# New order of all engines in the narrow attentions of a six-stage decoder

## The chip, the cores and the metric

The kernel runs on all 8 NeuronCores of one Trainium2 chip. The batch of 64 sequences is split, 8 to a core; the cores exchange nothing. The time is the device time of the slowest core in microseconds (us).

## The reference, cut to what matters

A decoder of two layers works on x of shape 64 x 128 x 128 (batch, tokens, channels), in fp32. Each of the six stages normalises x, computes and adds its result to x:

```
x = x + L0_attn(layernorm(x))                 # causal self attention, 16 heads of 8 channels
x = x + L0_xattn(layernorm(x), ctx, ctx)      # cross attention, 16 heads of 64, 77 context rows
x = x + L0_ffn(layernorm(x))                  # 8 experts, the best two of each token
x = x + L1_attn(layernorm(x))                 # self attention with relative position bias
x = x + L1_xattn(layernorm(x), ctx, ctx, mask)# cross attention, 16 heads of 8, mask 128 x 77
x = x + L1_ffn(layernorm(x))                  # 16 gated columns, one chosen for each token
```

The three stages with heads of 8 channels are the narrow attentions: self0, self1 and cross1. Each computes, for each sequence and head, softmax(q k^T + bias) v, then the output projection.

## The kernel before

**Stages and steps.** A core holds its 8 sequences as four pairs. A stage is a phase (0 to 5); pair p of phase f has its front in step 4f + p, so that the phases follow each other with an overlap of a few steps. The program is a loop over steps -1 to 25, each in four quarters r = 0 to 3. In each quarter every engine takes its share of each active phase; where two phases are active, `write_quarter` takes one part of each in turn (a part ends at `yield`). There is no scheduler: the order in which an engine's instructions stand in the program is the order in which it runs them, and counting semaphores hold one back until its inputs are there.

**The narrow chain.** `NarrowChain` holds self0 alone (phase 0, steps -1 to 5), and self1 and cross1 one behind the other (phases 3 and 4, steps 11 to 21). In step t a chain works on four pairs at once: `upcoming` (t + 1), whose x is normalised and transposed; `front` (t), whose q, k and v are projected; `middle` (t - 1), whose scores are made; `back` (t - 2), whose attention is finished. So self0 has a back in steps 2 to 5, the second chain in steps 14 to 21. cross0 (WideAttention) is active in steps 3 to 9, the expert mixture in 7 to 13, and the gated columns from step 19. In steps 1, 2 and 14 to 18 a narrow chain is alone.

**A pair's scores.** They are worked in four chunks (0 and 1: the two halves of the heads of the first sequence; 2 and 3 of the second), each 128 x 8 x 128, or 128 x 8 x 77 in cross1. A chunk passes: `multiply_scores` (TensorE, L414), `add_bias_to_scores` (VectorE, L554), `find_max` (VectorE, L560), `subtract_max` (GpSimd, L348), `exp_scores` (ScalarE, L478), `transpose_probs` (TensorE, L425, one set of two banks for all chunks), `copy_probsT` (ScalarE, L484, two buffers), `weigh_values` (TensorE, L441). A column of ones among the values gives the sums. Behind every second chunk come `copy_sumsT` (ScalarE, L490), `transpose_sums` (TensorE, L450) and `divide_by_sums` (VectorE, L567 and L570). The last pair of self0 and of cross1 is lean: its scores use one set of banks, one chunk in each quarter.

**Before and behind the scores.** `normalise` (VectorE, L139), `transpose_xn`, `copy_xnT` (L522), `project_qk` (L380 and L386), `copy_qk` (L499 and L502), `project_v` (L393), `copy_v` (L515). A pair ends with `transpose_heads` (L463), `copy_headsT` (L528), `project_out` (TensorE, L469) and `add_output` (VectorE, L578), which adds to x. `add_bias` (GpSimd, L356) adds the output bias to x.

**What stands around the chain.** At the start of each step VectorE runs `take_stats(step + 1)` (L120, L124) ahead of the phases, and GpSimd runs `find_rstd(step + 1)` (L129, L132), which waits for it:

```
if r == 0 and step + 1 < slots:
    core.find_rstd(pool, step + 1)
if (step, r) == (3, 0):
    cross0.setup_gpsimd(pool)      # memset of cross0's k_wide, L823
```

The waits that matter here:

```
exp_scores(chunk):    shifted_ready  >= 4 * n + chunk + 1
copy_probsT(chunk):   probsT_psum    >= 4 * n + chunk + 1
weigh_values(chunk):  probsT_ready   >= 4 * n + chunk + 1
transpose_probs(chunk): probs_ready  >= 4 * n + chunk + 1, probsT_ready >= 4 * n + chunk
transpose_heads:      heads_ready    >= 2 * n + 2
```

Of the kernel before, what the change touches and what calls it, by code (L numbers as in the profile page):

```python
# [581 lines left out]
class NarrowChain:  # L582
# [13 lines left out]
            upcoming.load_context(sync, upcoming_pair)  # L596

    def gpsimd(self, pool, t, r):
        (front, front_pair), (middle, middle_pair) = self.owner(t), self.owner(t - 1)
        if r == 1 and front:  # L600
            front.add_bias(pool, front_pair)
        if middle:
            middle.subtract_max(pool, middle_pair, r)

    def tensor(self, pe, t, r):
        (front, front_pair), (upcoming, upcoming_pair) = self.owner(t), self.owner(t + 1)
        (middle, middle_pair), (back, back_pair) = self.owner(t - 1), self.owner(t - 2)
        if middle and middle_pair in middle.lean_pairs:
            middle.multiply_scores(pe, middle_pair, [r])
            yield True  # L610
        elif middle and r % 2 == 0:
            middle.multiply_scores(pe, middle_pair, [r, r + 1])
# [12 lines left out]
        if r == 1:  # L625
            if back:
                back.transpose_probs(pe, back_pair, 3)
                yield True
                back.weigh_values(pe, back_pair, 2)
# [4 lines left out]
        if r == 2:  # L634
            if back:
                back.weigh_values(pe, back_pair, 3)
                yield True
            if middle:
                middle.transpose_probs(pe, middle_pair, 0)
                yield True  # L640
            if back:
                if not middle:

                    yield True
                back.transpose_sums(pe, back_pair, 1)
                yield True
            if upcoming:
                upcoming.transpose_xn(pe, upcoming_pair)
                yield True
        if r == 3:  # L650
            if middle:
                middle.transpose_probs(pe, middle_pair, 1)
                yield True
            if back:
                back.transpose_heads(pe, back_pair)
                yield True
            if middle:
                middle.weigh_values(pe, middle_pair, 0)
                yield True
            if back:  # L660
                back.project_out(pe, back_pair)
                yield True

    def scalar(self, act, t, r):
        (front, front_pair), (upcoming, upcoming_pair) = self.owner(t), self.owner(t + 1)
        (middle, middle_pair), (back, back_pair) = self.owner(t - 1), self.owner(t - 2)
        if r == 0 and back:
            back.exp_scores(act, back_pair, 3)
            yield True
            back.copy_sumsT(act, back_pair, 0)  # L670
            yield True
            back.copy_probsT(act, back_pair, 2)
            yield True
        if r == 1:
            if front:
                front.copy_qk(act, front_pair)
                yield True
            if back:
                back.copy_probsT(act, back_pair, 3)
                yield True  # L680
            if middle:
                middle.exp_scores(act, middle_pair, 0)
                yield True
        if r == 2:
            if front:
                front.copy_v(act, front_pair)
                yield True
            if back:
                back.copy_sumsT(act, back_pair, 1)
                yield True  # L690
            if middle:
                middle.exp_scores(act, middle_pair, 1)
                yield True
                middle.copy_probsT(act, middle_pair, 0)
                yield True
            if upcoming:
                upcoming.copy_xnT(act, upcoming_pair)
                yield True
        if r == 3:
            if middle:  # L700
                middle.exp_scores(act, middle_pair, 2)
                yield True
                middle.copy_probsT(act, middle_pair, 1)
                yield True
            if back:
                back.copy_headsT(act, back_pair)
                yield True

    def vector(self, dve, t, r):
        (front, front_pair), (upcoming, upcoming_pair) = self.owner(t), self.owner(t + 1)  # L710
        (middle, middle_pair), (back, back_pair) = self.owner(t - 1), self.owner(t - 2)
        if middle and middle_pair in middle.lean_pairs:
            middle.add_bias_to_scores(dve, middle_pair, r)
            yield True
        elif middle and r % 2 == 0:
            middle.add_bias_to_scores(dve, middle_pair, r)
            yield True
            middle.add_bias_to_scores(dve, middle_pair, r + 1)
            yield True
        if r == 0 and back:  # L720
            if not middle:

                yield True
            back.divide_by_sums(dve, back_pair, 0)
            yield True
        if middle:
            middle.find_max(dve, middle_pair, r)
            yield True
        if r == 2 and back:
            back.divide_by_sums(dve, back_pair, 1)  # L730
            yield True
        if r == 1 and upcoming:
            upcoming.normalise(dve, upcoming_pair)
            yield True
        if r == 3 and back:
            if not middle:

                yield True
            back.add_output(dve, back_pair)
            yield True  # L740


class WideAttention:
# [1529 lines left out]
```

## Time and profile before

| | |
|---|---|
| time, median of 3 runs | 469.15 us (467.18 to 469.16) |
| the profiled execution's own time | 467.88 us |
| its span on the slowest core | 466.0 us (the 8 cores: 458.0 to 466.0) |
| TensorE matmuls busy | 387.8 us (83%) |
| VectorE busy | 318.1 us (68%) |
| ScalarE busy | 226.1 us (49%) |
| GpSimd busy | 197.5 us (42%) |
| TensorE's granted clock, mean | 0.925 |
| DMA | 28 GB/s in the mean |

The span is the time from the first to the last instruction of a core; the device time lies 1.9 us above it here. A busy share is a mean over stages that have different limits. PE is TensorE, PEld its loading of weights, DVE VectorE, ACT ScalarE, POOL GpSimd. The granted clock is given as a share of 2.4 GHz.

### The profile page before, as it was taken

The page shows a single profiled execution, that of the slowest core. Times are in us where ns is not written, and L with a number is a line of the kernel's source. Part 1 is how long each engine was busy: PE and PEld are TensorE (multiplying, and loading weights), DVE is VectorE, ACT ScalarE, POOL GpSimd, SP SyncE. Part 2 cuts the span into 40 slices and gives each one's busy share as a digit, 9 for nine tenths or more (in the row PEclk, how much of TensorE's full clock was granted, in tenths as well). Part 3 has the DMA queues.
Part 4 walks back from the last instruction along what each step waited for, and adds up shares of the span by engine and source line. Part 5 has one row for each costly group of instructions (what it writes and reads, how often), then busy time and mean ns, then how long its engine had stood idle before and what let it go on. Part 6 is the DMA issues. An engine that isn't in the chain of part 4 may idle for free.

```text
span 466.0 us, 8832 instructions; the slowest of 8 cores (458.0 to 466.0 us)
## 1 busy us (share of the span) xinstructions
PE 387.8 (83%) x3329; PEld 309.5 (66%) x3329; DVE 318.1 (68%) x744; ACT 226.1 (49%) x377; POOL 197.5 (42%) x242
## 2 busy tenths in 40 slices
PE   2757877979999998889999979586867888898785
PEld 1335456658898987779999978354545665566464
DVE  2778566756886876846677745977758766464786
ACT  3357651542534555442223222457647777656432
POOL 3446792332322464211435232737446445344432
PEclk9899896988999999999999989959888999758999
DMA  6500000000360000110388400000000000000001
GB/s 127 161 1 1 2 1 0 1 7 1 113 168 1 1 1 2 32 31 1 77 92 92 92 0 2 1 0 8 8 2 8 7 2 1 1 2 0 1 11 37
DMA packets 13206, 12.83 MB, mean 28 GB/s; under 512 B 4219, under 2 KB 11563, under 8 KB 12780
## 3 DMA queue, kind: packets, MB, share of 16 engines
q1 hardware_dynamic: 13164, 12.26, 13.1%
q8 instruction: 27, 0.44, 0.4%
q14 instruction: 15, 0.12, 0.1%
HBM read 9.64 MB, written 2.62 MB: 26 GB/s over the span
## 4 chain that ended last, share of the span: by engine, by line
PE 58%; DVE 17%; ACT 8%; issue 8%; POOL 6%; DMA 1%; SPq 1%; POOLq 0%; DVEq 0%; ACTq 0%
PE banks L1279 6%; PE banks L425 5%; PE banks L414 5%; PE banks L957 3%; PE banks L1264 3%; PE banks L1265 3%; PE banks L1266 3%; PE banks L441 3%; PE banks L993 3%; ACT narrow_b_k_wide L502 3%; POOL narrow_b_scores L348 2%; DVE narrow_b_scores L554 2%; PE banks L968 2%; PE banks L935 2%; POOL narrow_a_scores L348 2%
## 5 line engine op out<-in xcount | busy, mean ns | idle before, releaser
L348 POOL TENSOR_TENSOR narrow_b_scores<-narrow_b_scores,narrow_b_row_max 128x1024 f32<-128x1024 f32 (+1 forms) x32 | 49.7, 1559 | 45.0 <-DVE narrow_b_row_max L560 45.0
L425 PE MATMUL banks<-ident,narrow_b_scores 128*128 128x128 f32 (+1 forms) x256 | 41.3, 314 | 13.1 <-ACT narrow_b_probsT L484 11.5
L1324 ACT ACTIVATE moe_gate<-banks 128x512 f32<-128x512 f32 x32 | 19.1, 597 | 62.1 <-PE banks L1266 62.0
L425 PEld LDWEIGHTS banks<-ident,narrow_b_scores 128*128 128x128 f32 (+1 forms) x256 | 33.4, 166 | 22.0 <-issue 18.2
L883 POOL TENSOR_TENSOR cross_probs<-cross_exps,cross_inv_sums 128x616 f32<-128x616 f32 x16 | 19.5, 1219 | 64.3 <-DVE cross_inv_sums L1150 64.3
L348 POOL TENSOR_TENSOR narrow_a_scores<-narrow_a_scores,narrow_a_row_max 128x1024 f32<-128x1024 f32 x16 | 30.3, 1900 | 32.9 <-DVE narrow_a_row_max L560 32.9
L1390 DVE TENSOR_TENSOR moe_hidden<-moe_gate,banks 128x512 f32<-128x512 f32 x32 | 22.0, 686 | 25.4 <-ACT moe_gate L1324 25.1
L484 ACT COPY narrow_b_probsT<-banks 128x1024 f32<-128x1024 f32 (+1 forms) x32 | 32.2, 1005 | 14.2 <-PE banks L425 14.2
L478 ACT ACTIVATE narrow_b_scores<-narrow_b_scores 128x1024 f32<-128x1024 f32 (+1 forms) x32 | 28.7, 897 | 15.1 <-POOL narrow_b_scores L348 15.0
L1279 PE MATMUL banks<-moe_wd,moe_hidden 128*128 128x128 f32 x256 | 34.7, 279 | 0.8 <-DVE moe_hidden L1390 0.5
L1279 PEld LDWEIGHTS banks<-moe_wd,moe_hidden 128*128 128x128 f32 x256 | 31.6, 194 | 1.6 <-issue 0.8
L560 DVE TENSOR_REDUCE narrow_b_row_max<-narrow_b_scores 128x8 f32<-128x1024 f32 (+1 forms) x32 | 31.2, 996 | 0.0
L1049 ACT ACTIVATE cross_exps<-cross_shifted 128x616 f32<-128x616 f32 x16 | 11.5, 717 | 35.1 <-DVE cross_shifted L1117 35.1
L578 DVE TENSOR_TENSOR x_all<-banks,x_all 128x256 f32<-128x256 f32 x12 | 5.1, 424 | 31.6 <-PE banks L469 31.6
L441 PE MATMUL banks<-narrow_b_probsT,narrow_b_v 128*32 128x128 f32 (+1 forms) x512 | 24.4, 317 | 0.4 <-ACT narrow_b_probsT L484 0.4
L1111 DVE TENSOR_REDUCE cross_row_max<-banks 128x4 f32<-128x308 f32 x32 | 14.9, 475 | 13.6 <-PE banks L957 13.5
L478 ACT ACTIVATE narrow_a_scores<-narrow_a_scores 128x1024 f32<-128x1024 f32 x16 | 17.0, 1064 | 14.5 <-POOL narrow_a_scores L348 14.5
L441 PEld LDWEIGHTS banks<-narrow_b_probsT,narrow_b_v 128*32 128x32 f32 (+1 forms) x512 | 14.0, 123 | 14.5 <-issue 10.8
L554 DVE TENSOR_TENSOR narrow_a_scores<-banks,self_mask 128x1024 f32<-128x1024 f32 x16 | 19.0, 1217 | 6.4 <-PE banks L414 6.4
L1500 POOL TENSOR_TENSOR moe_two_summed<-moe_weighted 128x256 f32<-128x256 f32 x12 | 8.8, 737 | 33.7 <-DVE moe_weighted L1374 33.7
L484 ACT COPY narrow_a_probsT<-banks 128x1024 f32<-128x1024 f32 x16 | 16.2, 1011 | 13.6 <-PE banks L425 13.6
L957 PE MATMUL banks<-cross_k_wide,cross_q 128*128 128x154 f32 x128 | 22.6, 305 | 0.0
(277 smaller groups left out, 1136.2 us busy)
## 6 DMA issues: line engine op xcount, KB each, us to landing
bias_lines<-self_line SPq DMA_DIRECT2D x1, 2048.0 KB, 23.9
moe_gate_raw<-in_moe_gate SPq DMA_DIRECT2D x1, 1024.0 KB, 5.6
moe_up_raw<-in_moe_up SPq DMA_DIRECT2D x1, 1024.0 KB, 9.5
moe_wd<-in_moe_down SPq DMA_DIRECT2D x1, 1024.0 KB, 11.8
self_bias<-bias_lines SPq DMA_DIRECT2D x1, 1024.0 KB, 7.5
x_all<-in_x SPq DMA_DIRECT2D x4, 128.0 KB, 5.4
self_w<-in_self_w SPq DMA_DIRECT2D x2, 256.0 KB, 3.1
cross_w_raw<-in_cross_wq SPq DMA_DIRECT2D x1, 512.0 KB, 7.5
```

The costliest lines, as they stand in the source:

```text
L348: pool.tensor_tensor(scores, scores, self.buf.row_max[:, chunk, :].unsqueeze(2).to_broadcast([TOK, 8, self.KL]), ALU.subtract).then_inc(se ...
L414: last = pe.matmul(bank, self.buf.q[rows, p % 2, u * TOK:(u + 1) * TOK], self.buf.k_wide[rows, p % 2, u, :, 0:self.KP], start=True, stop=True)
L425: last = pe.transpose(self.banks_probsT[0:self.KL, h * TOK:(h + 1) * TOK], self.buf.scores[:, chunk, h, 0:self.KL], self.core.ident[:, :])
L441: last = pe.matmul(self.bank_pv[32 * j:32 * j + 32, half * TOK:(half + 1) * TOK], self.buf.v[0:self.KL, n % 3, u, QUADS * half + j, odd, : ...
L478: act.activation(probs, probs, ACT.Exp).then_inc(self.s.probs_ready, 1)
L484: act.copy(self.buf.probsT[0:self.KL, chunk % 2, :], self.banks_probsT[0:self.KL, :]).then_inc(self.s.probsT_ready, 1)
L554: dve.tensor_tensor(self.buf.scores[:, chunk, :, 0:self.KL], self.banks_of(p, chunk)[:, :, 0:self.KL], bias, ALU.add).then_inc(self.s.bias ...
L560: dve.tensor_reduce(self.buf.row_max[:, chunk, :], self.buf.scores[:, chunk, :, 0:self.KL], AX.X, ALU.max).then_inc(self.s.max_ready, 1)
L883: pool.tensor_tensor(self.probs[:, r % 2, :, :], self.exps[:, r % 2, :, :], self.inv_sums[:, r % 2, :].unsqueeze(2).to_broadcast([TOK, 8, ...
L957: last = pe.matmul(self.banks_score[:, 4 * b + 2 * n:4 * b + 2 * n + 2, 0:CTX], self.q[:, par, tile, u * TOK:(u + 1) * TOK], self.k_wide[: ...
L1279: last = pe.matmul(self.bank_down[m % 2][:, at:at + C], self.hidden[:, e % 2, f, u * TOK:(u + 1) * TOK], self.wd[:, e * F_TILES + f, :], s ...
L1390: dve.tensor_tensor(self.hidden[:, e % 2, :, :], self.gate[:, e % 2, :, :], self.bank_up[e % 2].rearrange("p (f t) -> p f t", f=self.F_TILES),
```

## The change

Only `NarrowChain` is changed: the order of the parts in `gpsimd`, `tensor`, `scalar` and `vector`. No instruction is added or taken away, and no wait is changed. For each pair:

- GpSimd: the subtractions of chunks 0 and 1 stand in quarters 1 and 2 in place of 0 and 1; those of chunks 2 and 3 and the bias addition stand in quarter 0 of the next step.
- TensorE: both scores products of a pair that isn't lean stand in quarters 0 and 1 (before 0 and 2). `weigh_values(0)` goes from quarter 3 to quarter 0 of the next step; `weigh_values(2)` and (3) stand together in quarter 2. `transpose_xn` goes ahead of `transpose_probs(0)`, `transpose_heads` ahead of `transpose_probs(1)`, `transpose_sums(0)` from quarter 0 to 1.
- ScalarE: `copy_probsT(1)` goes from quarter 3 to the start of the next step; `copy_headsT` ahead of `exp_scores(2)`; `copy_xnT` ahead of `exp_scores(1)`; `copy_v` from quarter 2 to quarter 1.
- VectorE: bias and maxima of the chunks in the order b0 b1 m0, b2 m1, m2 b3, m3; `divide_by_sums(0)` goes to quarter 1, behind `find_max(1)`.

The diff, cut to its core:

```diff
     def gpsimd(self, pool, t, r):
...
-        if r == 1 and front:
-            front.add_bias(pool, front_pair)
-        if middle:
-            middle.subtract_max(pool, middle_pair, r)
+        if r == 0:
+            if back:
+                back.subtract_max(pool, back_pair, 2)
+            if back:
+                back.add_bias(pool, back_pair)
+            if back:
+                back.subtract_max(pool, back_pair, 3)
+        if r == 1:
+            if middle:
+                middle.subtract_max(pool, middle_pair, 0)
+        if r == 2:
+            if middle:
+                middle.subtract_max(pool, middle_pair, 1)

     def tensor(self, pe, t, r):
...
         if r == 0:
...
+            if middle and not lean:
+                middle.multiply_scores(pe, middle_pair, [0, 1])
+                yield True
+            if back:
+                back.weigh_values(pe, back_pair, 0)
+                yield True
             if back:
                 back.weigh_values(pe, back_pair, 1)
                 yield True
+            if back:
                 back.transpose_probs(pe, back_pair, 2)
                 yield True
-                back.transpose_sums(pe, back_pair, 0)
-                yield True
             if front:
                 front.project_qk(pe, front_pair)
                 yield True
         if r == 1:
...
+            if middle and not lean:
+                middle.multiply_scores(pe, middle_pair, [2, 3])
+                yield True
+            if back:
+                back.transpose_sums(pe, back_pair, 0)
+                yield True
             if back:
                 back.transpose_probs(pe, back_pair, 3)
                 yield True
...
         if r == 3:
...
+            if back:
+                back.transpose_heads(pe, back_pair)
+                yield True
             if middle:
                 middle.transpose_probs(pe, middle_pair, 1)
-                yield True
-            if back:
-                back.transpose_heads(pe, back_pair)
-                yield True
-            if middle:
-                middle.weigh_values(pe, middle_pair, 0)
                 yield True

     def scalar(self, act, t, r):
...
+        if r == 0:
+            if back:
+                back.copy_probsT(act, back_pair, 1)
+                yield True
+            if back:
+                back.exp_scores(act, back_pair, 3)
+                yield True
...
         if r == 3:
+            if back:
+                back.copy_headsT(act, back_pair)
+                yield True
             if middle:
                 middle.exp_scores(act, middle_pair, 2)
-                yield True
-                middle.copy_probsT(act, middle_pair, 1)
-                yield True
-            if back:
-                back.copy_headsT(act, back_pair)
                 yield True
```

## Rows read from the trace of the kernel before

**Rows 1.** The page, part 4: the chain that ended last, by engine.

```profile
PE 58%; DVE 17%; ACT 8%; issue 8%; POOL 6%; DMA 1%; SPq 1%; POOLq 0%; DVEq 0%; ACTq 0%
```

**Rows 2.** Timeline, `project_out`: start us, us, engine, line, operation [idle before <-releaser].

```profile
48.02 1.22 PE L469 MATMUL banks<-self_w,narrow_a_heads_outT 128*128 128x128 f32 x4 [2.44 <-ACT narrow_a_heads_outT L528]
66.64 0.71 PE L469 MATMUL banks<-self_w,narrow_a_heads_outT 128*128 128x128 f32 x4 [2.29 <-ACT narrow_a_heads_outT L528]
...
326.63 0.71 PE L469 MATMUL banks<-self_w,narrow_b_heads_outT 128*128 128x128 f32 x4 [2.73 <-ACT narrow_b_heads_outT L528]
344.64 1.07 PE L469 MATMUL banks<-self_w,narrow_b_heads_outT 128*128 128x128 f32 x4 [2.59 <-ACT narrow_b_heads_outT L528]
362.16 0.71 PE L469 MATMUL banks<-self_w,narrow_b_heads_outT 128*128 128x128 f32 x4 [0.48 <-ACT narrow_b_heads_outT L528]
375.10 0.71 PE L469 MATMUL banks<-self_w,narrow_b_heads_outT 128*128 128x128 f32 x4 [0.86 <-ACT narrow_b_heads_outT L528]
...
401.09 0.71 PE L469 MATMUL banks<-cross_w,narrow_b_heads_outT 128*128 128x128 f32 x4 [0.99 <-ACT narrow_b_heads_outT L528]
423.29 0.72 PE L469 MATMUL banks<-cross_w,narrow_b_heads_outT 128*128 128x128 f32 x4
```

**Rows 3.** Timeline of steps 15 and 16, all engines.

```profile
332.07 0.59 PE L386 MATMUL banks<-narrow_b_xnT,self_w 128*128 128x256 f32 x2
...
334.59 1.70 DVE L139 TENSOR_SCALAR narrow_b_xn<-x_all,moments,rstd 128x128 f32<-128x128 f32 x2
...
335.69 1.14 PE L414 MATMUL banks<-narrow_b_k_wide,narrow_b_q 32*128 32x512 f32 x8
...
336.87 2.36 DVE L554 TENSOR_TENSOR narrow_b_scores<-banks,self_bias 128x1024 f32<-128x1024 f32 x2 [0.58 <-PE banks L414]
...
340.43 3.75 POOL L348 TENSOR_TENSOR narrow_b_scores<-narrow_b_scores,narrow_b_row_max 128x1024 f32<-128x1024 f32 x2 [2.37 <-DVE narrow_b_row_max L560]
...
342.36 1.06 ACT L478 ACTIVATE narrow_b_scores<-narrow_b_scores 128x1024 f32<-128x1024 f32 x1 [2.03 <-POOL narrow_b_scores L348]
343.32 0.99 ACT L484 COPY narrow_b_probsT<-banks 128x1024 f32<-128x1024 f32 x1
...
345.75 0.42 DVE L578 TENSOR_TENSOR x_all<-banks,x_all 128x256 f32<-128x256 f32 x1 [3.79 <-PE banks L469]
...
347.33 0.70 POOL L132 TENSOR_TENSOR rstd<-var_eps,minus_half 128x2 f32<-128x2 f32 x1
...
348.49 1.09 PE L425 MATMUL banks<-ident,narrow_b_scores 128*128 128x128 f32 x8
...
350.32 0.29 DVE L570 TENSOR_TENSOR narrow_b_heads_out<-banks,narrow_b_inv_sum 128x128 f32<-128x128 f32 x1
350.53 2.33 DVE L560 TENSOR_REDUCE narrow_b_row_max<-narrow_b_scores 128x8 f32<-128x1024 f32 x2
```

**Rows 4.** Busy time by window (PE, PEld, DVE, ACT, POOL), PEclk the granted clock.

```profile
344.60:347.70 3.10, 3.06 (x16) 1.34 (x18) 1.16 (x5) 0.94 (x1) 0.57 (x2) 0.54 0.03 5
...
405.00:408.00 3.00, 3.00 (x15) 2.46 (x14) 0.57 (x3) 2.18 (x3) 0.00 (x0) 0.50 0.00 0
```

**Rows 5.** The normalisation's pieces, min/median/max ns of one.

```profile
L139 DVE TENSOR_SCALAR narrow_b_xn<-x_all,moments,rstd x16: 340/766/1017, 253.9 to 381.0; 128x128 f32<-128x128 f32 x16
```

**Rows 6.** Timeline of steps 18 and 19, chunks 77 wide.

```profile
384.83 2.41 POOL L348 TENSOR_TENSOR narrow_b_scores<-narrow_b_scores,narrow_b_row_max 128x616 f32<-128x616 f32 x2 [1.98 <-DVE narrow_b_row_max L560]
...
389.92 1.47 DVE L554 TENSOR_TENSOR narrow_b_scores<-banks,cross_mask 128x616 f32<-128x616 f32 x2
```

**Rows 7.** Timeline, ScalarE in step 21.

```profile
424.00 1.28 ACT L1797 ACT_TABLE_LOAD   x1
...
427.80 1.00 ACT L484 COPY narrow_b_probsT<-banks 77x1024 f32<-77x1024 f32 x1
```

**Rows 8.** Timeline, GpSimd in step 3.

```profile
51.49 4.24 POOL L823 MEMSET cross_k_wide<- 128x4928 f32 x1
```

More of the change, by code:

```diff
@@ L634, in tensor @@
         if r == 2:
+            if lean:
+                middle.multiply_scores(pe, middle_pair, [r])
+                yield True
+            if back:
+                back.weigh_values(pe, back_pair, 2)
+                yield True
             if back:
                 back.weigh_values(pe, back_pair, 3)
+                yield True
+            if upcoming:
+                upcoming.transpose_xn(pe, upcoming_pair)
                 yield True
@@ L657, in tensor @@
             if middle:
-                middle.weigh_values(pe, middle_pair, 0)
+                middle.transpose_probs(pe, middle_pair, 1)
                 yield True
@@ L666, in scalar @@
         (middle, middle_pair), (back, back_pair) = self.owner(t - 1), self.owner(t - 2)
[L667 to L673, printed above, removed]
+        if r == 0:
+            if back:
+                back.copy_probsT(act, back_pair, 1)
+                yield True
+            if back:
+                back.exp_scores(act, back_pair, 3)
+                yield True
+            if back:
+                back.copy_sumsT(act, back_pair, 0)
+                yield True
+            if back:
+                back.copy_probsT(act, back_pair, 2)
+                yield True
         if r == 1:
@@ L680, in scalar @@
                 yield True
+            if front:
+                front.copy_v(act, front_pair)
+                yield True
             if middle:
@@ L711, in vector @@
         (middle, middle_pair), (back, back_pair) = self.owner(t - 1), self.owner(t - 2)
[L712 to L720, printed above, removed]
+        lean = middle and middle_pair in middle.lean_pairs
@@ new lines, in vector @@
+        if r == 0:
+            if lean:
+                middle.add_bias_to_scores(dve, middle_pair, r)
+                yield True
+                middle.find_max(dve, middle_pair, r)
+                yield True
+            if middle and not lean:
+                middle.add_bias_to_scores(dve, middle_pair, 0)
+                yield True
+            if middle and not lean:
+                middle.add_bias_to_scores(dve, middle_pair, 1)
+                yield True
+            if middle and not lean:
+                middle.find_max(dve, middle_pair, 0)
+                yield True
@@ L721, in vector @@
+        if r == 1:
+            if lean:
+                middle.add_bias_to_scores(dve, middle_pair, r)
+                yield True
+                middle.find_max(dve, middle_pair, r)
+                yield True
+            if middle and not lean:
+                middle.add_bias_to_scores(dve, middle_pair, 2)
+                yield True
+            if middle and not lean:
+                middle.find_max(dve, middle_pair, 1)
+                yield True
             if not middle:
                 yield True
-            back.divide_by_sums(dve, back_pair, 0)
@@ L725, in vector @@
[L725 to L735, printed above, removed]
+            if back:
+                back.divide_by_sums(dve, back_pair, 0)
+                yield True
+            if upcoming:
+                upcoming.normalise(dve, upcoming_pair)
+                yield True
@@ new lines, in vector @@
+        if r == 2:
+            if lean:
+                middle.add_bias_to_scores(dve, middle_pair, r)
+                yield True
+                middle.find_max(dve, middle_pair, r)
+                yield True
+            if middle and not lean:
+                middle.find_max(dve, middle_pair, 2)
+                yield True
+            if middle and not lean:
+                middle.add_bias_to_scores(dve, middle_pair, 3)
+                yield True
+            if back:
+                back.divide_by_sums(dve, back_pair, 1)
+                yield True
@@ L736, in vector @@
+        if r == 3:
+            if lean:
+                middle.add_bias_to_scores(dve, middle_pair, r)
+                yield True
+                middle.find_max(dve, middle_pair, r)
+                yield True
+            if middle and not lean:
+                middle.find_max(dve, middle_pair, 3)
+                yield True
             if not middle:
                 yield True
-            back.add_output(dve, back_pair)
-            yield True
+            if back:
+                back.add_output(dve, back_pair)
+                yield True
```

34 lines of the change are left out of this document (15 added, 19 removed).

## The prediction

> **What bounds the kernel now.** I read the page first. The chain that ended last runs over TensorE for 58% of the span and over VectorE, ScalarE, GpSimd and issue gaps for the rest [rows 1]. No engine is the bound everywhere, so the change has to be priced step by step.
>
> Next I read the chain of waits and the timeline through the steps in which the narrow attentions run alone (14 to 18). I call P the end of `project_out`, the last TensorE work of a step; [rows 2] have it for steps 2, 3, 14 to 17, 19 and 20 as start plus duration: 49.24, 67.35, 327.34, 345.71, 362.87, 375.81, 401.80, 424.01. A step so takes 18.1 us in self0 (2 to 3), 18.4 (15), 17.2 (16), 12.9 (17; the same again for 18), and 12.9 to 13.0 for 19. The reader is to see that the step is a closed loop, no engine being busy all of it. It begins behind P: the `L578` addition and the statistics on VectorE; scores, values, transpose and `project_qk` on TensorE; `copy_qk`; `project_v`; scores 2 and 3; their bias and maxima; and then GpSimd's subtraction of chunk 2 at 340.43, its exponential, `copy_probsT` of chunk 1, `copy_headsT` and `project_out` [rows 3]. The last four follow each other because in ScalarE's queue `copy_headsT` stands behind `exp_scores(2)` and `copy_probsT(1)`.
>
> **What the change takes out.** Chunk 2's subtraction (340.43 to the exponential at 342.36: 1.93), the exponential (0.96 until the copy starts) and the copy of chunk 1 (0.99) no longer stand between `divide_by_sums(1)` and `project_out`: 3.9 us off the end of each step. Scores 2 and 3 no longer wait for `copy_qk` and `project_v`: from `project_qk`'s end (332.66) to the scores' start (335.69) that is another 3.0 us. Taken alone this is a large gain.
>
> **What it puts in their place.** GpSimd's queue is in order. `find_rstd(step + 1)` stands ahead of the phases in quarter 0, and it waits for `take_stats(step + 1)`, which stands on VectorE behind `add_output` of the step before. Chunk 2's subtraction is now behind it. So it can't start before the rstd instruction ends: 347.33 + 0.70 = 348.03, that is P + 2.3 [rows 3]. Queued behind that waiting instruction: subtractions 2 and 3, the bias addition, both new subtractions; for them wait `exp_scores(2)`, behind that in ScalarE's queue `copy_probsT(1)`, and for that `weigh_values(1)`, behind which stand `transpose_probs(2)`, `project_qk` and, new, scores 2 and 3. A self step from P, all from [rows 3]:
> - rstd 2.3; subtraction 1.9: 4.2; exponential 1.0: 5.2; copy of chunk 1 1.0: 6.2
> - `weigh_values(1)` 0.6 (an estimate: 16 matmuls against the 8 of the transpose, which take 1.1; it lies below that): 6.8; `transpose_probs(2)` 1.0: 7.8; `project_qk` 0.9 (two products that overlap, each in two pieces, the second's row 0.59 long; between 0.6 and 1.2): 8.7; scores 1.1: 9.8
> - VectorE, in its new order: bias 2 1.1, maximum 1.1, division 0.5 (0.4 to 0.6, below a maximum), normalisation 1.7, maximum 1.1, bias 3 1.1, division 0.5: 7.3, so 17.1
> - `transpose_heads` 0.4, `transpose_probs(1)` 1.0, `project_out` 0.7: P' = 19.2.
>
> The moved `weigh_values(0)` lies in the new idle time of TensorE and costs nothing there; without that cover it costs its 0.6. The moved bias addition of GpSimd (0.7) stands behind subtraction 2 and delays only subtraction 3, which ends at 6.8 and whose exponential (7.8) is followed by the copy of chunk 2 at 7.8 to 8.8, late by nothing that counts here.
>
> **The clock.** TensorE is now idle from about P + 1.7 to P + 6.2. Before, it stood idle for 2.6 us ahead of `project_out` at 344.64 [rows 2], and the stretch behind it ran at a granted clock of 0.54, the lower level of 1.2 GHz, for 3.1 us [rows 4]. Half of 3.1 us is 1.5. In the new order it falls on the values, transpose and projections behind the 4.5 us of idle time, all on the path: self step 20.7. Bounds: 0 if the clock stays up, 3 if the low stretch lasts twice as long.
>
> The price of the normalisation also has two ends. Two pieces take 1.70 while GpSimd subtracts, and one alone as little as 0.34 [rows 3, 5]. In the new order they meet subtraction 1, so I take 1.7; unhindered, 0.7, the step is 1.0 shorter. The Trainium skill (SBUF — State Buffer, section "Who interferes with whom") has an exclusive lock here, one side blocking for the whole instruction: by it the normalisation ends 1.9 + 0.4 after the maximum, 0.1 later than my 0.5 + 1.7. The trace's pairing of 0.34 and 1.70 fits it.
>
> **The sum over steps.** Subtraction of a 77-wide chunk takes 1.2, bias 0.75 [rows 6]; exponential, maximum and division I take as 0.7, 0.7, 0.5, scaled from the 128-wide ones.
> - Step 15: 20.7 for 18.4: +2.3. Step 16, the keys narrower (0.2 less): 20.4 for 17.2: +3.2.
> - Step 17: chunks at the back 128 wide, in the middle 77 wide. Scores end at 9.3; VectorE 3.4 to the normalisation's end, and then TensorE's two transposes and the sums' (1.8), division 0.5, 2.2 to P': 17.2, with the clock 18.7, for 12.9: +5.8.
> - Steps 18 and 19: subtraction and exponential 1.0 shorter, 0.2 less in the normalisation: 17.5 for 12.9 and 13.0: +4.6 and +4.5.
> - Step 14: its entry has no addition to wait for, and chunk 2's maximum comes a bias earlier: 326.8 for 327.3: -0.5.
> - Step 20, shared with the columns: before, TensorE is busy all through, 22.2 us. It has some 3 us of work before the copy of chunk 1 at P + 5.2: a hole of +2.
> - Step 21: `exp_scores(3)` now comes behind the columns' first Gelu and before their next. Each change of function costs a table load of 1.28 [rows 7]: two more. The copy of chunk 2 started at 427.80, P + 3.8; now 5.2, load and Gelu 1.75, load and exponential 2.0, load and Gelu 1.9, sums 0.3 = P + 11.1: +7. Lower bound 3.5 (the two loads hidden, and 1.2 of the chain).
> - self0: step 3 has, behind rstd and ahead of subtraction 2, the memset of 128 x 4928, 4.24 on the trace and 3.8 on the path before [rows 8]: 20.7 + 3.7 = 24.4 for 18.1: +6.3. Step 2 begins with no addition to wait for: +1.5. Steps 4 and 5 share TensorE with cross0: transpose 2 comes 4 us later, and VectorE's projections no longer stand behind the division for about 2: +2 each.
>
> Sum: 2.3 + 3.2 + 5.8 + 4.6 + 4.5 - 0.5 + 2 + 7 = 28.9, and self0 11.8: 40.7. The profiled execution took 467.88 us, its span being 466.0; the median of the runs shown is 469.15, 1.3 above. 467.9 + 40.7 = 508.6; I say 508.
>
> **The rivals.**
> 1. The holes are filled where another phase runs. Then steps 4, 5, 20, 21 cost nothing: 40.7 - 13 = 27.7, 496. If step 20 also loses part of its long slow stretch (a granted clock of 0.50 with TensorE never idle in the row from 405 [rows 4]; a third of 22.2 is 7), 488. For it: TensorE is the chain there. Against: an in-order queue can't pass the waiting `weigh_values(1)`.
> 2. The clock stays low. The same row shows a busy TensorE that did not regain 2.4 GHz. If `transpose_heads`, transpose 1 and `project_out` are slow too, each of about ten steps costs 2 more: 528. The Trainium skill (TensorE: Matmul & The Clock Gate, section "Part 1: The HAM clock gate") says that activity releases the throttle; by that rule this rival drops out and 508 stands. The row from 405 speaks against the rule, the return after 347.7 for it.
> 3. Faster: subtraction 2 isn't held. If the statistics are ready early enough for it to start right behind subtraction 1, at about P - 3, the values, transpose 2 and scores follow P directly, scores 2 and 3 end at about P + 5 in place of 9.8, and the self step is 14.5 (3.9 saved), a 77-wide one some 12.5 (0.4 saved): over three or four self steps and the others about -18, 450. It decides at the point where the subtraction starts: P - 0.1 makes a self step equal (20.7 - 18.4 = 2.3 earlier), P - 2.3 a 77-wide one. For it: 3.9 + 3.0 us really leave the old path. Against: the addition's row at 345.75 comes before the statistics on the same queue.
> 4. No change: the two sides cancel, 468. It needs the clock price gone and the subtraction at about P.
>
> **How the numbers follow.** The forecast 0.55 (own range 498 to 518); rival 1 0.22; rival 2 0.14; rival 3 0.05; rival 4 0.04. The range takes in rival 1's 488 and most of rival 2: 486 to 526. Faster by over 0.5% (about what a measurement of this kernel can tell from no change) 0.05, within 0.5% 0.02, slower 0.93; the other half of rival 4 is slower by a little.
>
> **What would show it.** In the profile after: in steps 15 to 19 subtraction 2 starts right behind `L132`, 2.3 after P; the intervals between the ends of `L469` are near 20.7, 20.4, 18.7, 17.5, 17.5; TensorE waits for `narrow_b_probsT` (`L484`) at `L441` for 4 us a step and runs at half clock after it; VectorE stands idle before the bias of chunk 2; two more table loads near the end. The prediction is wrong if the subtraction starts before P, if the low clock is missing or lasts, or if shared steps grow by nothing.

## The result, and the profile after

The changed kernel takes 510.64 us (median of 4 runs), the kernel before 469.15: a ratio of 1.0893, 95% interval 1.0843 to 1.0943. The forecast was 508. The profiled execution took 510.21 us, its slowest core, number 7, has a span of 508.4; the other seven lie at 502.5 to 505.0. In one of the four runs (537.53 us) the cores of one die ran at a lower granted clock; such runs enter no ratio here, nor the time of the kernel with added transposes.

The rows that answer to [rows 2]: `project_out` in the timeline of the changed kernel's slowest core (start us, us).

```profile
50.15 0.61 PE L469 MATMUL banks<-self_w,narrow_a_heads_outT 128*128 128x128 f32 x4
75.86 0.61 PE L469 MATMUL banks<-self_w,narrow_a_heads_outT 128*128 128x128 f32 x4
...
337.10 0.61 PE L469 MATMUL banks<-self_w,narrow_b_heads_outT 128*128 128x128 f32 x4
357.69 0.61 PE L469 MATMUL banks<-self_w,narrow_b_heads_outT 128*128 128x128 f32 x4
379.60 1.06 PE L469 MATMUL banks<-self_w,narrow_b_heads_outT 128*128 128x128 f32 x4
398.78 0.61 PE L469 MATMUL banks<-self_w,narrow_b_heads_outT 128*128 128x128 f32 x4
415.97 0.61 PE L469 MATMUL banks<-cross_w,narrow_b_heads_outT 128*128 128x128 f32 x4
433.39 0.61 PE L469 MATMUL banks<-cross_w,narrow_b_heads_outT 128*128 128x128 f32 x4
458.52 1.06 PE L469 MATMUL banks<-cross_w,narrow_b_heads_outT 128*128 128x128 f32 x4
478.08 0.71 PE L469 MATMUL banks<-cross_w,narrow_b_heads_outT 128*128 128x128 f32 x4
```

The ends (start plus duration) give the length of each step:

| step | before | predicted | after |
|---|---|---|---|
| 3 | 18.1 | 24.4 | 25.7 |
| 4 | 28.6 | 30.6 | 28.8 |
| 5 | 25.8 | 27.8 | 29.6 |
| P of step 14 | 327.3 | 338.6 | 337.7 |
| 15 | 18.4 | 20.7 | 20.6 |
| 16 | 17.2 | 20.4 | 22.4 |
| 17 | 12.9 | 18.7 | 18.7 |
| 18 | 12.9 | 17.5 | 17.2 |
| 19 | 13.1 | 17.5 | 17.4 |
| 20 | 22.2 | 24.2 | 25.6 |
| 21 | 12.4 | 19.4 | 19.2 |
| behind step 21 | 29.6 | 29.6 | 29.6 |

The loss lies in the steps that have a back pair, and only in them; what follows step 21 is as long as before. The table has the slowest core of each kernel. The other seven cores of the changed kernel have the same steps within 0.7 us, but for step 16, which is 20.2 to 20.5 us there, and step 3, which is 24.6 or 24.7 on four of them. The kernel before differs more from core to core: step 15 takes 16.4 to 19.0 us in it, step 20 takes 15.5 to 22.2.

Why a step is longer is seen in step 15, by the timeline of the changed kernel, which answers to [rows 3] (in brackets the idle time ahead of the instruction, and what ended it).

```profile
339.33 0.70 POOL L132 TENSOR_TENSOR rstd<-var_eps,minus_half 128x2 f32<-128x2 f32 x1
339.99 1.90 POOL L348 TENSOR_TENSOR narrow_b_scores<-narrow_b_scores,narrow_b_row_max 128x1024 f32<-128x1024 f32 x1
...
341.93 1.06 ACT L478 ACTIVATE narrow_b_scores<-narrow_b_scores 128x1024 f32<-128x1024 f32 x1 [5.12 <-POOL narrow_b_scores L348]
...
342.89 0.99 ACT L484 COPY narrow_b_probsT<-banks 128x1024 f32<-128x1024 f32 x1
...
343.94 1.08 PE L441 MATMUL banks<-narrow_b_probsT,narrow_b_v 128*32 128x128 f32 x16 [4.58 <-ACT narrow_b_probsT L484]
...
344.95 1.97 PE L425 MATMUL banks<-ident,narrow_b_scores 128*128 128x128 f32 x8
...
347.90 1.14 PE L414 MATMUL banks<-narrow_b_k_wide,narrow_b_q 32*128 32x512 f32 x8
...
349.07 1.22 DVE L554 TENSOR_TENSOR narrow_b_scores<-banks,self_bias 128x1024 f32<-128x1024 f32 x1 [6.73 <-PE banks L414]
...
351.50 1.90 POOL L348 TENSOR_TENSOR narrow_b_scores<-narrow_b_scores,narrow_b_row_max 128x1024 f32<-128x1024 f32 x1 [5.22 <-DVE narrow_b_row_max L560]
...
351.83 1.91 DVE L139 TENSOR_SCALAR narrow_b_xn<-x_all,moments,rstd 128x128 f32<-128x128 f32 x2
```

P of step 14 is 337.71. Subtraction 2 starts 2.3 us behind it, in the very moment in which the rstd instruction lets go; ScalarE, TensorE, VectorE and then GpSimd again follow in single file, each idle for 4.6 to 6.7 us until its turn. The transpose at 344.95 takes 1.97 us where it took 1.09 [rows 3]: TensorE has its low clock, as the windows show (PE, PEld, DVE, ACT, POOL busy; then the clock).

```profile
338.30:341.30 3.00, 1.06 (x24) 0.38 (x16) 2.97 (x7) 0.00 (x0) 2.16 (x3) 1.00 0.03 5
343.90:347.40 3.50, 3.46 (x27) 2.93 (x28) 0.00 (x0) 1.77 (x3) 2.38 (x2) 0.53 0.00 0
```

### The profile page after: what moved, and what is told of

Same layout as the page of the kernel before. It is cut to its first block, busy times and chain, and to the rows that moved or that the text cites. A ratio compares the mean times of both kernels' runs of the same rounds, so it can differ in the third digit from the quotient of the medians.

```text
span 508.4 us, 8834 instructions; the slowest of 8 cores (502.5 to 508.4 us)
## 1 busy us (share of the span) xinstructions
PE 399.1 (78%) x3329; PEld 321.9 (63%) x3329; DVE 316.8 (62%) x744; ACT 231.3 (45%) x379; POOL 197.3 (39%) x242
## 4 chain that ended last, share of the span: by engine, by line
PE 56%; DVE 20%; issue 8%; ACT 8%; POOL 7%; DMA 1%; SPq 0%; POOLq 0%; DVEq 0%; ACTq 0%
PE banks L425 8%; PE banks L1345 6%; PE banks L441 4%; PE banks L414 4%; PE banks L1330 3%; PE banks L1331 3%; PE banks L1332 3%; PE banks L1023 2%; PE banks L1059 2%; POOL narrow_b_scores L348 2%; ACT narrow_b_probsT L484 2%; PE banks L1048 2%; PE banks L1034 2%; PE banks L1001 2%; DVE narrow_a_row_max L560 2%
## 5 line engine op out<-in xcount | busy, mean ns | idle before, releaser
L425 PE MATMUL banks<-ident,narrow_b_scores 128*128 128x128 f32 (+1 forms) x256 | 47.0, 345 | 1.2 <-ACT narrow_b_probsT L484 1.2
L478 ACT ACTIVATE narrow_b_scores<-narrow_b_scores 128x1024 f32<-128x1024 f32 (+1 forms) x32 | 28.6, 895 | 42.5 <-POOL narrow_b_scores L348 42.4
L441 PE MATMUL banks<-narrow_b_probsT,narrow_b_v 128*32 128x128 f32 (+1 forms) x512 | 23.2, 319 | 30.7 <-ACT narrow_b_probsT L484 26.2
L1390 ACT ACTIVATE moe_gate<-banks 128x512 f32<-128x512 f32 x32 | 19.1, 598 | 60.4 <-PE banks L1332 60.4
L425 PEld LDWEIGHTS banks<-ident,narrow_b_scores 128*128 128x128 f32 (+1 forms) x256 | 39.8, 187 | 5.8 <-issue 5.6
L348 POOL TENSOR_TENSOR narrow_a_scores<-narrow_a_scores,narrow_a_row_max 128x1024 f32<-128x1024 f32 x16 | 30.4, 1902 | 26.9 <-DVE narrow_a_row_max L560 26.9
L484 ACT COPY narrow_b_probsT<-banks 128x1024 f32<-128x1024 f32 (+1 forms) x32 | 32.2, 1005 | 16.4 <-PE banks L425 16.4
L129 POOL TENSOR_TENSOR var_eps<-moments,eps_col 128x2 f32<-128x2 f32 x24 | 4.7, 197 | 84.4 <-DVE moments L124 84.4
L554 DVE TENSOR_TENSOR narrow_a_scores<-banks,self_mask 128x1024 f32<-128x1024 f32 x16 | 19.2, 1216 | 25.8 <-PE banks L414 25.8
L554 DVE TENSOR_TENSOR narrow_b_scores<-banks,self_bias 128x1024 f32<-128x1024 f32 x16 | 19.1, 1214 | 20.4 <-PE banks L414 20.3
L554 DVE TENSOR_TENSOR narrow_b_scores<-banks,cross_mask 128x616 f32<-128x616 f32 x16 | 12.4, 788 | 29.4 <-PE banks L414 29.4
L478 ACT ACTIVATE narrow_a_scores<-narrow_a_scores 128x1024 f32<-128x1024 f32 x16 | 17.0, 1062 | 25.6 <-POOL narrow_a_scores L348 25.6
L441 PE MATMUL banks<-narrow_a_probsT,narrow_a_v 128*32 128x128 f32 x256 | 11.5, 309 | 19.4 <-ACT narrow_a_probsT L484 17.0
L1115 ACT ACTIVATE cross_exps<-cross_shifted 128x616 f32<-128x616 f32 x16 | 11.5, 717 | 28.6 <-DVE cross_shifted L1183 28.6
## 6 DMA issues: line engine op xcount, KB each, us to landing
moe_up_raw<-in_moe_up SPq DMA_DIRECT2D x1, 1024.0 KB, 10.3
moe_wd<-in_moe_down SPq DMA_DIRECT2D x1, 1024.0 KB, 12.3
```

Of the source, the lines that this page charges most:

```text
L348: pool.tensor_tensor(scores, scores, self.buf.row_max[:, chunk, :].unsqueeze(2).to_broadcast([TOK, 8, self.KL]), ALU.subtract).then_inc(se ...
L425: last = pe.transpose(self.banks_probsT[0:self.KL, h * TOK:(h + 1) * TOK], self.buf.scores[:, chunk, h, 0:self.KL], self.core.ident[:, :])
L441: last = pe.matmul(self.bank_pv[32 * j:32 * j + 32, half * TOK:(half + 1) * TOK], self.buf.v[0:self.KL, n % 3, u, QUADS * half + j, odd, : ...
L478: act.activation(probs, probs, ACT.Exp).then_inc(self.s.probs_ready, 1)
L484: act.copy(self.buf.probsT[0:self.KL, chunk % 2, :], self.banks_probsT[0:self.KL, :]).then_inc(self.s.probsT_ready, 1)
L554: dve.tensor_tensor(self.buf.scores[:, chunk, :, 0:self.KL], self.banks_of(p, chunk)[:, :, 0:self.KL], bias, ALU.add).then_inc(self.s.bias ...
```

## The experiments

Eleven kernels were run, each in rounds with the kernel before, whose median was 468.65, 469.11 and 469.07 us in the three groups. The first six take the mechanism apart, the last five are on step 21 and on combinations. A time is the median; a ratio is that to the kernel before.

### What holds subtraction 2

```diff
-                    if r == 0 and step + 1 < slots:
+                    has_back = 2 <= step <= 5 or 14 <= step <= 21
+                    if r == 0 and step + 1 < slots and not has_back:
                         core.find_rstd(pool, step + 1)
...
                     for phase, t in active(step):
                         phase.gpsimd(pool, t, r)
+                        if r == 0 and step + 1 < slots and has_back and isinstance(phase, NarrowChain):
+                            core.find_rstd(pool, step + 1)
```

> The changed kernel with one edit: in the steps that have a back pair, GpSimd's find_rstd stands behind the narrow chain's quarter-0 work in place of ahead of it. Theory (the subtraction of chunk 2 is held by the rstd instruction, which is held by the addition and the statistics): chunk 2's subtraction starts ahead of P, and the scores of chunks 2 and 3 end near P + 5.3 in place of 10. Self step near 15 us (20.6 now), 77-wide step near 12.3 (17.2 now), kernel near 461 us. Rival (the new order's row of VectorE work behind the late scores, and TensorE's order, are the cost, whatever GpSimd does): steps shorten by less than 2 us each, kernel above 490.

Measured: 448.69 us, 0.9569 (0.9551 to 0.9588). Self steps 14.3 and 14.1, 77-wide ones 11.5 and 11.7. One helper call of two small instructions, moved behind three others in one queue, is worth 62 us, and turns a kernel 9% slower than the one before into one 4% faster. The theory stands, and the rival (above 490) falls. The expected 461 was 12 us too high; steps that share the engines with another phase shortened too, step 5 by 7.4 us and step 20 by 11.8 (13.8 for 25.6).

The second kernel puts GpSimd's part back:

```diff
-        if r == 0:
-            if back:
-                back.subtract_max(pool, back_pair, 2)
...
+        if r == 1 and front:
+            front.add_bias(pool, front_pair)
+        if middle:
+            middle.subtract_max(pool, middle_pair, r)
```

> The changed kernel with GpSimd's part alone put back: the subtraction of chunk r in quarter r of the pair's own step and the bias addition in quarter 1, TensorE, ScalarE and VectorE in their new order. Theory: again nothing stands between the maximum of chunk 2 and its subtraction; near 459 us, 2 us below the kernel with find_rstd behind, as the memset of step 3 isn't ahead of it either. Rival (the new orders of the other three engines are the cost): above 490.

Measured: 441.15 us, 0.9407 (0.9391 to 0.9424), with the same 14.3 and 11.5 us. So the new orders of TensorE, ScalarE and VectorE are a gain of 28 us, and GpSimd's new order, with `find_rstd` where it stands, a loss of 69. This run's rival (above 490) falls as well; its theory's 459 was 18 us too high.

Between these two kernels lie 7.5 us, 5.9 of them by P of step 2. The timeline of the first (`find_rstd` behind) shows there, on VectorE and GpSimd:

```profile
39.38 5.86 DVE L139 TENSOR_SCALAR narrow_a_xn<-x_all,moments,rstd 128x128 f32<-128x128 f32 x2
...
40.89 4.20 POOL L889 MEMSET cross_k_wide<- 128x4928 f32 x1
```

With nothing to wait for, the memset of step 3 runs ahead into step 2. The normalisation starts beside a subtraction (39.05 to 40.95) and ends 0.15 us behind the memset's end: it takes 5.86 us. In the mended kernel below, whose memset stands elsewhere, it starts at the same 39.38 beside the same subtraction and takes 1.91. That gave the next edit its second use.

```diff
-                    if (step, r) == (3, 0):
-                        cross0.setup_gpsimd(pool)
...
                     for phase, t in active(step):
                         phase.gpsimd(pool, t, r)
...
+                    if (step, r) == (3, 0):
+                        cross0.setup_gpsimd(pool)
```

> The changed kernel with one edit: in step 3 the memset of cross0's k_wide stands behind the narrow chain's subtractions 2 and 3 in place of ahead of them. Theory (what is ahead of subtraction 2 in GpSimd's queue is on the path): step 3 shortens from 25.7 us by 3.7 to 22.0, kernel near 507 us. Rival (step 3 is set by something else): step 3 within 1 us, kernel at 510.6.

Measured: 502.37 us, 1.0719 (1.0670 to 1.0768). Step 3 takes 20.6 us, 5.1 less than 25.7 (3.8 to 5.1 less, core by core), where 3.7 was expected, and the kernel is 4.6 us below the expected 507. The rival falls. That what exceeds 3.7 is the shorter low clock (a granted clock of 0.92 in step 3, for 0.80) is argued from the windows and was not tried by itself. The slowest cores of the two profiles lie 7.4 us apart: 5.1 are step 3, and 1.9 are step 16 (20.5 for 22.4), which on the changed kernel's slowest core has an extra low stretch.

### What the low clock costs

```diff
                 back.weigh_values(pe, back_pair, 0)
+                if middle and self.phase == 3 and 3 <= t <= 7:
+                    back.keep_warm(pe, 32)
                 yield True
...
+    def keep_warm(self, pe, count):
+        for _ in range(count):
+            pe.transpose(self.bank_pv[:, 256:256 + TOK], self.core.ident[:, :], self.core.ident[:, :])
```

> The changed kernel with 32 transposes of the identity added to TensorE between weigh_values(0) and weigh_values(1) in steps 15 to 19, into columns of the value bank that nothing reads. They fill some 3.6 us of its idle time and add no wait. Theory (1.5 us of each step are the low clock behind the idle time, 3.4 in step 16): steps 15 to 19 shorten by 1.2 to 1.5 us each and step 16 by some 3, kernel near 502 us. Rival (the low clock costs nothing, as the other engines set the pace): kernel within 2 us of 510.6.

Measured: 502.3 us (its two runs of 502.81 and 501.79), 1.0711 (1.0680 to 1.0741). Steps 15 to 19 take 19.1, 18.9, 16.6, 15.6 and 15.8 us, shorter by 1.5, 3.5, 2.1, 1.6 and 1.6 on the slowest cores. Against the other cores of the changed kernel (21.2, 20.5, 18.4, 17.2 and 17.4 on core 0) they are shorter by 2.1, 1.6, 1.8, 1.6 and 1.6. The window over step 15 has TensorE at its full clock of 2.4 GHz all through:

```profile
334.00:353.10 19.10, 15.22 (x169) 11.66 (x168) 12.99 (x19) 11.53 (x18) 9.06 (x7) 1.00 0.03 6
```

Adding 3.7 us of useless work to the engine on the path made each step shorter: the term for the low clock is shown by itself, forecast as 1.5 us and measured as 1.5 to 2.1 where a step has one low stretch. It is larger where the stretch is longer: step 15 has a granted clock of 0.92 on the changed kernel's slowest core (20.6 us) and of 0.84 on core 0 (21.2). The steps gained 10.3 us and the kernel some 8: step 21 has no added transposes, and on the profile's slowest core it took 24.7 us for 19.2, at a granted clock of 0.50 from 450.00 to 469.80.

### One part of the change alone

On the kernel before:

```diff
             if middle:
+                if back:
+                    back.copy_headsT(act, back_pair)
+                    yield True
                 middle.exp_scores(act, middle_pair, 2)
                 yield True
                 middle.copy_probsT(act, middle_pair, 1)
                 yield True
-            if back:
+            elif back:
                 back.copy_headsT(act, back_pair)
```

> The kernel before with one part of the change alone: ScalarE's copy_headsT ahead of the exponential of chunk 2 and the copy of chunk 1. Theory (3.9 us of each step's end were subtraction 2, its exponential and the copy of chunk 1 ahead of the heads' copy; TensorE's idle time ahead of project_out goes with them, and its low clock): self steps from 18 to near 15 us, 77-wide steps from 12.9 to near 12, kernel near 450 us. Rival (the gain of the mended kernel is from the early scores and VectorE's new order): above 462.

Measured: 453.18 us, 0.9686 (0.9638 to 0.9735). Self steps 14.5 (15, 16), 77-wide ones 12.1. This part, the heads' copy ahead of the exponential, gives 16 us by itself. The rival (above 462) falls.

```diff
-        elif middle and r % 2 == 0:
-            middle.multiply_scores(pe, middle_pair, [r, r + 1])
+        elif middle and r < 2:
+            middle.multiply_scores(pe, middle_pair, [2 * r, 2 * r + 1])
```

> The kernel before with copy_headsT ahead, and TensorE's scores of chunks 2 and 3 at the head of quarter 1 in place of quarter 2; VectorE's order is that of before. Theory: VectorE comes to bias 2 only behind the normalisation, so that the early scores give 0.6 us a step and no more: kernel 3 to 5 us below the one with the heads' copy alone. Rival (scores behind project_v were worth 3.0 us a self step): 10 us below it.

Measured: 451.01 us, 0.9633 (0.9584 to 0.9682), 2.2 below the kernel with the heads' copy alone, short of the expected 3 to 5, and the two intervals overlap, so that a gain isn't certain. The rival's 10 us fall. The timeline agrees with the reason given: in step 17 the early scores are ready at 354.97, and VectorE takes them at 356.85, directly behind its normalisation.

### Step 21

The prediction had put two more table loads into it. In the kernel with the exponential ahead they are gone:

```diff
                 back.copy_probsT(act, back_pair, 1)
-                yield True
+                if middle:
+                    yield True
             if back:
                 back.exp_scores(act, back_pair, 3)
                 yield True
```

> The changed kernel with one edit: where there is no middle pair (steps 5 and 21), ScalarE's copy of chunk 1 and the exponential of chunk 3 form one part, so that the columns' Gelu comes behind both. Theory: two table loads fewer, step 21 3 to 4 us shorter than its 19.2, kernel near 507 us. Rival (the loads lie in waiting time): step 21 within 0.5 us, kernel within 1 us of 510.6.

Measured: 510.36 us, 1.0872 (1.0844 to 1.0900), step 21 19.1: the rival, no gain. In the changed kernel, ScalarE and TensorE in step 21 (P of step 20 is 459.58):

```profile
464.74 1.28 ACT L1863 ACT_TABLE_LOAD   x1
...
466.19 1.91 PE L1735 MATMUL banks<-columns_wc,columns_xnT 128*128 128x512 f32 x2
466.52 1.28 ACT L478 ACT_TABLE_LOAD   x1
...
467.89 1.92 PE L425 MATMUL banks<-ident,narrow_b_scores 128*77 128x128 f32 x8
...
468.56 1.28 ACT L1846 ACT_TABLE_LOAD   x1
...
470.60 1.02 ACT L484 COPY narrow_b_probsT<-banks 77x1024 f32<-77x1024 f32 x1
```

The loads are there, but transpose 2 ends only at 469.81, behind the columns' product and at half clock. With transpose 2 ahead of that product as well:

```diff
+            last = not middle and self.phase == 3
             if back:
                 back.weigh_values(pe, back_pair, 0)
-                yield True
+                if not last:
+                    yield True
             if back:
                 back.weigh_values(pe, back_pair, 1)
-                yield True
+                if not last:
+                    yield True
             if back:
                 back.transpose_probs(pe, back_pair, 2)
```

> The changed kernel with chunk 3's exponential ahead of the columns' Gelu, as in the run that gained nothing, and besides in step 21 TensorE's values 0 and 1 and transpose 2 as one part, so that the columns' product of 2.3 us at half clock stands behind transpose 2. Theory (the two table loads were hidden, as transpose 2 came late behind that product; with both gone step 21 is shorter): step 21 from 19.2 to near 16.5 us, kernel near 508. Rival (step 21 is set by the hole at its start and by nothing behind it): within 1 us of 19.2 and of 510.6.

Measured: 512.17 us, 1.0933 (1.0875 to 1.0992), step 21 19.6. The rival stands: now the copy of chunk 2 waits in ScalarE's queue behind the columns' Gelu, which waits for the product. Whichever comes first, transpose and product both start behind the hole, which lasts from the short products of the columns (until 460.85) to the values at 464.77, 5.2 us behind P, in the changed kernel.

### The best version

The mended kernel has `find_rstd` and the memset behind the chain's work and the exponential ahead of the Gelu, all three edits above.

> The changed kernel with find_rstd behind the narrow chain's quarter-0 work, the memset of step 3 behind both, and chunk 3's exponential ahead of the columns' Gelu. With find_rstd behind alone, the memset ran while VectorE normalised, and the normalisation took 5.9 us in place of 1.9: theory: that goes, kernel near 443 us, P of step 2 near 46.5 in place of 52.0. Rival (the memset's 4.2 us cost the same wherever it stands): 448.

Measured: 436.52 us, 0.9323 (0.9274 to 0.9372), 6.5 below the expected 443, with P of step 2 at 45.9 (expected 46.5). The memset no longer lengthens the normalisation, and the rival's 448 falls. What each of the three edits gives in this kernel was not tried one by one. Its steps 14 and 15 in the timeline (P of step 14 is 311.82, of step 15 326.12):

```profile
311.21 1.90 POOL L348 TENSOR_TENSOR narrow_b_scores<-narrow_b_scores,narrow_b_row_max 128x1024 f32<-128x1024 f32 x1 [0.15 <-DVE narrow_b_row_max L560]
311.76 1.00 ACT L484 COPY narrow_b_probsT<-banks 128x1024 f32<-128x1024 f32 x1
...
313.44 0.70 POOL L132 TENSOR_TENSOR rstd<-var_eps,minus_half 128x2 f32<-128x2 f32 x1
...
315.72 1.14 PE L414 MATMUL banks<-narrow_b_k_wide,narrow_b_q 32*128 32x512 f32 x8
...
316.89 1.23 DVE L554 TENSOR_TENSOR narrow_b_scores<-banks,self_bias 128x1024 f32<-128x1024 f32 x1 [0.44 <-PE banks L414]
```

Scores 2 and 3 start 3.9 us behind P, where the changed kernel has 10.2 (347.90 less 337.71), and VectorE waits for them 0.4 us in place of 6.7. The profiled spans lie 29.5 us apart (466.0 and 436.5), and 26.9 of them are there by P of step 19. Steps 20 and 21 together add 2.5: 13.8 for 22.2 us, but then 18.3 for 12.4. Neither length belongs to the order alone. The windows over step 20 of the kernel before, on its slowest core and on core 3:

```profile
401.80:424.00 22.20, 22.20 (x142) 14.92 (x145) 12.21 (x36) 11.62 (x18) 8.19 (x11) 0.54 0.00 1
403.20:418.60 15.40, 13.05 (x140) 8.79 (x140) 13.31 (x36) 10.60 (x17) 6.97 (x10) 1.00 0.01 2
```

And over step 21 of the mended kernel, on its slowest core and on core 1:

```profile
388.70:406.90 18.20, 15.25 (x111) 10.15 (x111) 7.17 (x29) 9.27 (x16) 6.70 (x11) 0.72 0.00 0
391.50:403.80 12.30, 10.88 (x112) 6.91 (x111) 6.53 (x28) 8.24 (x15) 4.72 (x8) 0.99 0.00 0
```

The same order in the same execution takes 22.2 or 15.5 us, and 18.3 or 12.3, by where TensorE's low clock falls. Core 3 of the kernel before needs 28.5 us for the two steps, the eight cores of the mended kernel 28.9 to 32.1: a gain of the new order in them is not shown.

Two more combinations do no better. GpSimd in the order of before, with the memset moved alone:

> The changed kernel with GpSimd's part put back to the order of before, and the memset of step 3 behind that chain's quarter 0. Theory (with GpSimd in the old order nothing of it is on the path, and a memset behind subtraction 0 delays only subtraction 1): within 2 us of the 441.2 of the kernel without the memset's move. Rival (the mended kernel's 436.5 came from the memset's place): 436.5.

Measured: 443.22 us, 0.9477 (0.9445 to 0.9509), 2.1 above the 441.15: the theory, by a hair outside its 2 us, and not the rival's 436.5. The memset now stands ahead of subtraction 1 in step 3, which takes 18.2 us for 14.5.

> The mended kernel (find_rstd behind the chain's quarter-0 work, memset behind both, exponential of chunk 3 ahead of the Gelu) with step 21's values 0 and 1 and transpose 2 as one part. Theory: 1 to 2 us less in step 21 (18.3 now), kernel near 435, the fastest of all. Rival (the columns' product put later costs as much): 436.5 or more.

Measured: 439.10 us, 0.9391 (0.9355 to 0.9426), step 21 19.0: the rival. The mended kernel without it has the lowest median of all; its interval overlaps with that of this one by a little.

## Why the prediction was right, and where it was not

**The held subtraction: right, and shown.** Subtraction 2 starts at P + 2.3, the copy of chunk 1 ends at P + 6.2, scores 2 and 3 start at P + 10.2 (8.7 and the 1.5 of the clock). With the hold gone, and nothing else, the gain that the change has in it appears: 448.7, rival 3's mechanism with its price of 450. That the two numbers lie so close is in part luck: the 77-wide steps took 11.5 us for its 12.5 and step 20 gained 8.4 that it had not named, while step 21 and the memset in step 2 took that back again.

**The sum by steps: right to 0.3 us in 15, 17, 18, 19 and 21.** The changed kernel's span is 42.4 above that of before, the forecast's sum 40.7. VectorE's row in the working adds up to 7.1 where it is written as 7.3; in the trace it takes 7.4 (349.07 to 356.48).

**The low clock: right** in its mechanism and near in its size: the transposes added to the idle time gave back 1.5 to 2.1 us for the 1.5. It was missed that a stretch can come twice: in step 16 of the slowest core `project_out` took 1.06 us at half clock, and the step 22.4 for the forecast's 20.4. Rival 2 made this a property of every step. Among the steps in which the chain is alone it was one step of one core; but in step 20 TensorE was busy and at half clock for some 20 us (439.40 to 459.60: busy 20.13 us, granted clock 0.50), `project_out` with it.

**The normalisation: 1.91 us, not 1.70.** It starts at 351.83, a third of a microsecond into the subtraction of 351.50, and its end lies 0.34 behind the subtraction's end of 353.40. The first piece lasts until GpSimd is done, the second is unhindered. By the Trainium skill (SBUF — State Buffer, "Who interferes with whom") the one that comes later blocks for the whole instruction; the trace agrees, as the normalisation ends 2.3 us behind the maximum (353.74 against 351.42), which is the 1.9 + 0.4 of that estimate. Which of the pieces' durations holds depends on what follows on GpSimd: before, a bias addition came right behind the subtraction and held the second piece too. It ends at 336.21, the normalisation at 336.29.

```profile
335.48 0.73 POOL L356 TENSOR_TENSOR x_all<-x_all,self_b_out 128x256 f32<-128x256 f32 x1
```

**Step 21: the step of the prediction that failed is its two table loads.** The size, +7, came out (+6.8), and the copy of chunk 2 starts at P + 11.0 for 11.1; the cause did not. The loads stand in the trace, but in time in which ScalarE would wait for transpose 2: without them the copy starts at P + 10.3, and the step still takes 19.1 us. So the right size is luck. What the runs show in the loads' place is a late transpose 2, behind the hole at the step's head and at half clock. That the hole sets the step's length is argued and not shown: the kernels without the hold take 12.3 to 20.9 us in it, by kernel and core.

**The shared steps: mis-sized, with errors of both signs.** Step 4 was priced at +2 and took +0.2, step 5 at +2 and took +3.8, step 20 at +2 and took +3.4. Their sum, +7.4 for +6, hid it. Two more errors nearly cancelled: step 16 came out 2.0 us above its price, and P of step 14 moved by 2.7 less than the end of self0 did, for the 0.5 of the sum. So the total is closer than its terms. Step 3 took 25.7 for 24.4; with the memset behind it loses 5.1, not 3.7.

**Rival 1** (holes filled by the other phase) held in step 4 alone. Its note on step 20's slow stretch was no guide to the changed kernel, where the stretch stayed; it is gone in step 20 of the mended kernel's slowest core (granted clock 1.00, 13.8 us) and on core 3 of the kernel before.

What stays open is what decides when TensorE falls to half clock in steps 20 and 21. The mended kernel takes 12.3 us in step 21 on cores 0, 1 and 6, whose step 20 takes 16.8 or 16.9, then 15.1 and 15.6 on cores 7 and 4, and 18.2 or 18.3 on cores 2, 3 and 5. So the low clock is much of step 21's length there; whether it is all of it, and in the changed kernel too, was not tried.

## What to carry to other kernels

Before a step's work is moved to the head of the next step, read what already stands at the head of that queue and what it waits for: here two small instructions that wait for the end of the last step closed a loop over four engines. A reordering that loses may hold a gain inside: undo it engine by engine before it is thrown away. And an engine's setup that ran in idle time needs a new look once the waits around it are gone, since it can run ahead into a neighbour's work.

## What the runs showed of the hardware

- Useless work can shorten the path: 32 transposes in TensorE's idle time kept it at 2.4 GHz (granted clock 1.00 over step 15) and took 1.5 to 3.5 us from each of five steps.
- A memset on GpSimd of 4.2 us, which only writes, held up VectorE: the normalisation's two pieces took 1.91 us beside a subtraction of 1.9 us, and 5.86 us where the memset followed on that subtraction.
- A TensorE that is never idle can stay at 1.2 GHz for long: nearly all of the 22.2 us of step 20 on core 2 of the kernel before (granted clock 0.54), while core 3 ran the same work in the same execution at 2.4 GHz in 15.5 us.
